# One joint sort of both images' rows for the second mixture of experts, in 88 tiles

### What does this kernel compute?

```python
logits = layernorm(x) @ gate_w + gate_b          # 16 experts
top 2 of softmax(logits), gates renormalised
y = sum over the 2 chosen e of gate_e * ((silu(t @ w1[e]) * (t @ w2[e])) @ w3[e])   # hidden width 256
```

### What does the change do?

Both images' rows go into one sorted list of 88 tiles. Of image 0, only the first 20 tiles (`J0`), all full tiles of one expert, are computed as image 0's; its other full tiles, 16 tiles that hold the rest of image 0's rows of each expert and are filled up with image 1's rows, and image 1's own tiles are computed behind image 1's scatter, 68 in all. Image 0's logits come from unnormalised rows as image 1's do, with one product in the dense stage (`LB 0`) and one beside `XZ 0` (`LZ 0`); its normed rows are all written by ScalarE, and its choice, prefix sums and slots (`RP 0`, `RS 0`) stand inside image 1's taps. The experts of the tiles are worked out in a phase of their own (`RJ`).

```diff
-    J = -(-((2 * NT + (P - 1) * EX[1]) // P) // RING) * RING
-    WORDS = J // RING
+    FULL = NB * 2 * NT // P
+    JB = ((2 * NT - (P - 1) * EX[1]) // P // RING * RING, 0)
+    JB = (JB[0], FULL + EX[1] - JB[0])
+    JT, J0, JC = sum(JB), JB[0], FULL - JB[0]
+    WORDS = [n // RING for n in JB]
...
-        xs_dram = [nc.dram_tensor(f"sorted_x{b}", (J * P, XR), fp32).ap() for b in range(NB)]
-        yt_dram = [nc.dram_tensor(f"returned{b}", (2 * NT + J * P, P), fp32).ap() for b in range(NB)]
+        xs_dram = nc.dram_tensor("sorted_x", (JT * P, XR), fp32).ap()
+        yt_dram = nc.dram_tensor("returned", (NB * 2 * NT + JT * P, P), fp32).ap()
...
-            *every(56, 2, groups("AN", "XL", 0)), (61, ("XC", 0)), (62, ("XCE", 0)), (62, ("GN", "XC", 0)), (65, ("GS", "XC", 0)), (67, ("GQ", "XC", 0)),
+            *every(56, 2, groups("AN", "XL", 0)), (61, ("XC", 0)), (62, ("XCE", 0)), (62, ("GN", "XC", 0)), (63, ("LB", 0, 0)), (64, ("LB", 0, 1)), (65, ("GS", "XC", 0)), (67, ("GQ", "XC", 0)),
...
-                  *taps(1, 0, 9), *groups("XZ", 0), *groups("AN", "XL", 1), *taps(1, 9, 24), *routing(1, 0), *taps(1, 24, 54),
-                  *choice(1, 0, 1, 6), ("GN", "XM", 1), ("KW", 6, "hc_ready", 2 * NB), ("GS", "XM", 1), ("RP", 0), ("GQ", "XM", 1), ("XMH", 1), ("RS", 0),
+                  *taps(1, 0, 9), *[(kind, 0, g) for g in range(NG) for kind in ("XZ", "LZ")], *groups("AN", "XL", 1), *taps(1, 9, 15),
+                  *normed("LR", 1, 0)[:3], ("RC", 1, 0, 0), ("RE", 1, 0), *groups("LT", "LR", 1, 0), *choice(1, 0, 1, 6), *taps(1, 15, 42), ("RP", 0), *taps(1, 42, 54),
+                  ("RS", 0), ("GN", "XM", 1), ("KW", 6, "hc_ready", 2 * NB), ("GS", "XM", 1), ("GQ", "XM", 1), ("XMH", 1), ("RJ", 0),
                   *[("XU", 1, n) for n in range(8)], ("GN", "XU", 1), ("KW", 30, "up_out", 8 * NB), ("GS", "XU", 1), ("GQ", "XU", 1), ("KW", 10, "up_out", 8 * NB), *groups("XUH", 1), *[(kind, 1, g) for g in range(NG) for kind in ("XZ", "LZ")],
-                  *normed("LR", 1, 1)[:3], ("RC", 1, 1, 0), ("RE", 1, 1), *groups("LT", "LR", 1, 1), ("KW", 34, "up_out", 8 * NB), *choice(1, 1, 1, 6), ("RP", 1), ("KW", 16, "up_out", 8 * NB), ("RS", 1),
+                  *normed("LR", 1, 1)[:3], ("RC", 1, 1, 0), ("RE", 1, 1), *groups("LT", "LR", 1, 1), ("KW", 34, "up_out", 8 * NB), *choice(1, 1, 1, 6), ("RP", 1), ("KW", 16, "up_out", 8 * NB), ("RS", 1), ("RJ", 1),
...
-            return ln[0] in ("LNA", "LR", "XL") and not (g % 2 == 0 and tuple(ln) in (("LNA", 0), ("LNA", 1), ("XL", 1), ("LR", 1, 0)))
+            return ln[0] in ("LNA", "LR", "XL") and not (g % 2 == 0 and tuple(ln) in (("LNA", 0), ("LNA", 1), ("XL", 1)))
...
-            last = b * (J // RING) + J // RING - 1
+            last = JT // RING - 1 if b else (EX[1] + 2 * NT // P) // RING - 1
...
+                joint = EX[1] // RING
+                tiles = q if b == 0 else FULL // RING + q if q < joint else J0 // RING + q - joint
...
+                    nc.gpsimd.tensor_scalar(TNR[b][:, :, P], HOME, float(2 * NT * b), None, ALU.add).then_inc(S("homes_set"), 1)
+                    nc.gpsimd.tensor_scalar(NEXT[b][:, :, 0], HOME, float(2 * NT * b + TG), None, ALU.add).then_inc(S("homes_set"), 1)
...
-                for j in range(J):
+                for j in range(JB[b]):
                     k = ring_turn(b, j // RING)[1]
                     if j % RING == 0:
-                        pool.wait_ge(S("tails_read"), b * (J // RING) + j // RING + 1)
-                    pool.wait_ge(S("y_ready"), b * J + j + 1)
-                    nc.gpsimd.indirect_dma_start(yt_dram[b], bass.IndirectOffsetOnAxis(ap=HOMES[b][:, j:j + 1], axis=0),
+                        pool.wait_ge(S("tails_read"), b * (J0 // RING) + j // RING + 1)
+                    pool.wait_ge(S("y_ready"), b * J0 + j + 1)
+                    nc.gpsimd.indirect_dma_start(yt_dram, bass.IndirectOffsetOnAxis(ap=HOMES[b][:, j:j + 1], axis=0),
...
-                    if (l, b) == (1, 1):
-                        dve.wait_ge(S("conv_logits"), 1)
-                        link(tt(RT[:, 0, 0:c], LGP[:, :], banks[7][:, 0:c], ALU.add))
-                        link(tt(row(0), row(0), over_e(ln_set(("LR", 1, 1))[:, 5, :]), ALU.mult))
+                    if l == 1:
+                        dve.wait_ge(S("conv_logits"), b + 1)
+                        link(tt(RT[:, 0, 0:c], LGP[b][:, :], banks[7][:, 0:c], ALU.add))
+                        link(tt(row(0), row(0), over_e(ln_set(("LR", 1, b))[:, 5, :]), ALU.mult))
                         link(tt(row(0), row(0), over_t(GB[:, :]), ALU.add))
                         link(nc.vector.tensor_reduce(v[0], row(0), AX, ALU.max))
                         tt(row(0), row(0), over_e(v[0]), ALU.subtract).then_inc(S("logit_shift"), 1)
...
+                over, base, delta, room, first_c, ids = (JS[:, k, 0:E] for k in range(6))
+                tmp = RT[:, 1, 0:c].rearrange("p (e t) -> p e t", t=TT)
                 nc.vector.tensor_copy(cnt, run_[:, :, TT - 1])
                 link(tt(tot, run_, tot, ALU.subtract))
 
-                tmp = RT[:, 1, 0:c].rearrange("p (e t) -> p e t", t=TT)
-                link(tt(tmp, cnt.unsqueeze(2).broadcast_to([P, E, TT]), T128.unsqueeze(1).broadcast_to([P, E, TT]), ALU.is_gt))
+                if b == 0:
+                    link(ts(over, cnt, float(P - 1), None, ALU.subtract))
+                else:
+                    link(tt(over, cnt, room, ALU.subtract))
+                link(tt(tmp, over.unsqueeze(2).broadcast_to([P, E, TT]), T128.unsqueeze(1).broadcast_to([P, E, TT]), ALU.is_gt))
                 link(nc.vector.tensor_reduce(nt, tmp, AX, ALU.add))
                 link(nc.vector.tensor_tensor_scan(en, ONE[:, 0:E], nt, 0.0, ALU.mult, ALU.add))
                 link(tt(st, en, nt, ALU.subtract))
-
-                link(nc.vector.scalar_tensor_tensor(RT[:, 4, 0:c].rearrange("p (t e) -> p e t", e=E), st.unsqueeze(2).broadcast_to([P, E, TT]),
-                                                    float(P), tot, ALU.mult, ALU.add))
-                link(tt(row(4), row(4), banks[6][:, 0:c].rearrange("p (t e) -> p t e", e=E), ALU.add))
+                if b == 0:
+                    link(ts(ids, JI[:, 0:E], float(FULL), None, ALU.add))
+                    link(ts(room, nt, float(P), None, ALU.mult))
+                    link(ts(base, st, float(P), None, ALU.mult))
+                    link(tt(delta, base, room, ALU.add))
+                    link(nc.vector.scalar_tensor_tensor(delta, ids, float(P), delta, ALU.mult, ALU.subtract))
+                else:
+                    link(nc.vector.scalar_tensor_tensor(delta, st, float(P), first_c, ALU.mult, ALU.add))
+
+                link(tt(row(4), tot.rearrange("p e t -> p t e"), banks[6][:, 0:c].rearrange("p (t e) -> p t e", e=E), ALU.add))
+                link(tt(row(1), row(4), over_t(room), ALU.is_ge))
+                link(tt(row(1), row(1), over_t(delta), ALU.mult))
+                link(tt(row(4), row(4), over_t(base), ALU.add))
+                link(tt(row(4), row(4), row(1), ALU.add))
                 for k in range(2):
                     link(tt(row(0), row(2 + k), row(4), ALU.mult))
                     link(nc.vector.tensor_reduce(v[2], row(0), AX, ALU.add))
@@ -1381,29 +1397,64 @@
                         link(ins)
                 ins.then_inc(S(f"routed{b}"), 1)
 
-                jh = J // 2
-                ej = EJ[:, 0:E * jh].rearrange("p (j e) -> p j e", e=E)
-                for hh in range(2):
-                    link(tt(ej, en.unsqueeze(1).broadcast_to([P, jh, E]), JI[:, hh * jh:(hh + 1) * jh].unsqueeze(2).broadcast_to([P, jh, E]), ALU.is_le))
-                    link(nc.vector.tensor_reduce(RT[:, 1, hh * jh:(hh + 1) * jh], ej, AX, ALU.add))
-                link(nc.vector.tensor_scalar_min(RT[:, 1, 0:J], RT[:, 1, 0:J], float(E - 1)))
-                er = RT[:, 1, 0:J].rearrange("p (g r) -> p g r", r=RING)
-                link(tt(er, er, POW.unsqueeze(1).broadcast_to([P, WORDS, RING]), ALU.mult))
-                link(nc.vector.tensor_reduce(RV4[:, 0:WORDS], er, AX, ALU.add))
-                nc.vector.tensor_copy(EPK[b][:, :], RV4[:, 0:WORDS]).then_inc(S(f"experts{b}"), 1)
+            def tile_experts(b):
+                E = EX[1]
+                cnt, nt, st, en = (RS[:, k, 0:E] for k in range(4))
+                over, base, delta, room, first_c, ids, full_late = (JS[:, k, 0:E] for k in range(7))
+
+                def ended(out, j):
+
+                    n = out.shape[1]
+                    ej = EJ[:, 0:E * n].rearrange("p (j e) -> p j e", e=E)
+                    link(tt(ej, en.unsqueeze(1).broadcast_to([P, n, E]), JI[:, j:j + n].unsqueeze(2).broadcast_to([P, n, E]), ALU.is_le))
+                    link(nc.vector.tensor_reduce(out, ej, AX, ALU.add))
+
+                def packed(values, to):
+
+                    n = to.shape[1]
+                    er = values.rearrange("p (g r) -> p g r", r=RING)
```

(98 more changed lines are left out.)

38 lines of the change are left out of this document (18 added, 20 removed).

### What does the profiler show before the change?

One profiled execution on the slowest core, in us unless ns is written; L12 is line 12 of the kernel. 1 busy time (PEld: TensorE's weight loads), 2 busy tenths in 40 slices (PEclk: granted clock), 3 DMA queues, 4 the chain that ended last, 5 costly groups with the idle time before them and its releaser, 6 DMA issues.

```text
span 709.3 us, 16510 instructions
## 1 busy us (share of the span) xinstructions
PE 578.8 (82%) x5612; PEld 487.9 (69%) x5613; DVE 357.1 (50%) x1036; ACT 356.1 (50%) x846; POOL 425.7 (60%) x484
## 2 busy tenths in 40 slices
PE   2577788779699999999999989896279999999900
PEld 2456677567377776677776667686279999999900
DVE  6987778655500612020013653578635565555523
ACT  4476687975563535751125524225046665666500
POOL 1677798755775686663342200067777777777771
PEclk9699999998788899999997879988679999999955
DMA  9452222211355453231490000011143333333536
GB/s 302 151 145 76 83 77 83 57 54 42 132 185 197 146 174 133 91 134 46 139 315 26 1 0 1 0 38 50 49 114 96 95 96 98 99 94 97 201 115 214
DMA packets 59041, 75.33 MB, mean 106 GB/s; under 512 B 9470, under 2 KB 49366, under 8 KB 58302
## 3 DMA queue, kind: packets, MB, share of 16 engines
q1 hardware_dynamic: 51614, 60.49, 27.5%
q0 software_dynamic: 5632, 11.62, 4.9%
q10 hardware_dynamic: 1728, 2.36, 0.9%
HBM read 57.96 MB, written 23.81 MB: 115 GB/s over the span
## 4 chain that ended last, share of the span: by engine, by line
PE 59%; POOL 12%; DVE 11%; issue 7%; ACT 7%; DMA 3%; SPq 0%; POOLq 0%; ACTq 0%; DVEq 0%
PE bank L829 13%; PE bank L791 9%; PE bank L895 8%; PE bank L774 8%; PE bank L840 6%; POOL gathered_or_att L573 3%; POOL padded_or_w L564 3%; POOL returned L644 3%; PE bank L860 2%; PE bank L319 2%; POOL gathered_or_att L582 2%; PE bank L726 2%; ACT normed L940 2%; PE bank L820 2%; DVE ln_stats L1126 2%
## 5 line engine op out<-in xcount | busy, mean ns | idle before, releaser
L608 POOL TENSOR_TENSOR padded_or_w<-padded_or_w,gathered_or_att 128x384 f32<-128x384 f32 x96 | 95.5, 1000 | 76.5 <-ACT padded_or_w L1014 73.0
L625 POOL DMA_INDIRECT sorted_x<-normed,slot x72 | 72.7, 1010 | 91.3 <-DVE slot L1379 69.8
L644 POOL DMA_INDIRECT returned<-gathered_or_att,home_of_slot x104 | 102.6, 987 | 31.7 <-issue 22.9
L1014 ACT ACTIVATE padded_or_w<-bank,moe_b 128x384 f32<-128x384 f32 x96 | 55.4, 579 | 102.8 <-PE bank L774 102.6
L791 PEld LDWEIGHTS bank<-moe_or_conv,padded_or_w 128*128 128x128 f32 x576 | 82.7, 202 | 32.1 <-issue 10.9
L791 PE MATMUL bank<-moe_or_conv,padded_or_w 128*128 128x128 f32 x576 | 86.0, 288 | 0.0
L774 PE MATMUL bank<-chan_major,moe_or_conv 128*128 128x384 f32 x192 | 83.4, 522 | 0.0
L1408 DVE TENSOR_TENSOR att_or_moe<-att_or_moe,bank 128x256 f32<-128x256 f32 x104 | 43.6, 420 | 58.3 <-ACT att_or_moe L1028 29.4
L664 PE MATMUL bank<-padded_or_w 64*64 64x64 f32 x1152 | 47.0, 232 | 27.2 <-issue 15.4
L664 PEld LDWEIGHTS bank<-padded_or_w 64*64 64x64 f32 x1152 | 41.0, 144 | 36.4 <-issue 36.4
L1028 ACT ACTIVATE att_or_moe<-bank 128x256 f32<-128x256 f32 x104 | 39.9, 383 | 49.0 <-PE bank L829 48.9
(11 more groups left out here) (195 smaller groups left out, 1135.2 us busy)
## 6 DMA issues: line engine op xcount, KB each, us to landing
gathered_or_att<-combine SPq DMA_DIRECT2D x24, 768.0 KB, 4.2
padded_or_w<-windows SPq DMA_DIRECT2D x192, 48.0 KB, 2.0
sorted_x<-in_pad_rows SPq DMA_DIRECT2D x26, 260.0 KB, 7.5
padded_or_w<-sorted_x SPq DMA_DIRECT2D x26, 260.0 KB, 3.1
padded_or_w<-in_moe_w SPq DMA_DIRECT2D x8, 512.0 KB, 5.3
qy<-returned SPq DMA_DIRECT2D x6, 384.0 KB, 5.0
out<-residual ACTq DMA_DIRECT2D x12, 192.0 KB, 2.1
normed<-returned SPq DMA_DIRECT2D x6, 384.0 KB, 5.3
```

What stands on the lines that cost most here:

```text
L608: nc.gpsimd.tensor_tensor(HB[n % DRING], HB[n % DRING], GB_[k % 3][:, n % 4, :], ALU.mult).then_inc(S("gated"), 1)
L625: nc.gpsimd.indirect_dma_start(xs_dram[b], bass.IndirectOffsetOnAxis(ap=POS[b][:, k, t:t + 1], axis=0), TNR[b][:, t, :], None).then_inc(S( ...
L644: nc.gpsimd.indirect_dma_start(yt_dram[b], bass.IndirectOffsetOnAxis(ap=HOMES[b][:, j:j + 1], axis=0), YR[k * RING + j % RING], None).then ...
L1014: nc.scalar.activation(HB[n % DRING], banks[HBANK[n % 2]][:, 0:DG], ACT.Gelu, bias=B1C[:, e:e + 1]).then_inc(S("gelu"), 1)
```

### What were the times without the change?

| what | value |
| --- | --- |
| median of three runs | 710.01 us |
| profiled execution, its own time | 711.12 us |
| its span in the trace | 709.3 us |
| mean granted TensorE clock | 0.901 |
| busy: TensorE, VectorE, ScalarE, GpSimd | 578.8, 357.1, 356.1, 425.7 us |

### What happened to the run time?

The edit saved 3.6% of the run time.

The changed kernel took 685.62 us (median of 4 runs, 682.4 to 690.58) against 711.46 us for the kernel before: a ratio of 0.9641, 95% interval 0.9562 to 0.9721. The profiled execution took 683.36 us and its span is 681.3 us, 28.0 us shorter than the span before. The forecast was 675 us, range 665 to 688. In all that follows, the medians take in every execution of a kernel and the ratios leave out those more than 1.5% above its fastest one.

The account below looks back on a forecast made before the run. GpSimd's indirect DMAs bound the kernel: image 1's scatter from 500 to 546.5 us, 88 returns to 659, 15.4 us to the end, 674.5 in the trace, 35 us less (20 returns, 14 queueing). Predicted 675 us, range 665 to 688.

Parts of the forecast that it names:

- the returns: GpSimd's indirect DMAs that return tiles: 88 of 1.28 us, 112.6 us, ending at 659; 16 fewer save 20 us.
- the queueing: Image 1's scatter on GpSimd no longer waits behind image 0's scatter, which saves 14 us.
- The bound was GpSimd's queue, not computing: From 464.5 us on, GpSimd never rests: 176 indirect DMAs x 1.30 us = 229 us; TensorE runs ahead at 1.44 us a tile.
- The scatter no longer queues: Image 0's scatter (46.5 us) moves into image 1's taps, ends near 495 us; image 1's starts once its slots are there.
- TensorE close behind GpSimd, its clock recovering: TensorE does 20 tiles, waits until about 552 us, then 68 x 1.44 = 98 us to 655; GpSimd ends last, by little.
- The one rival with a much slower end, 770 us: TensorE's clock stays at half through the 68 joint tiles: 2.9 us each, 197 us, end near 770; held unlikely, slower 0.02.
- image 1's slots (the row numbers that its scatter waits for) at 500 us: Image 1's slots come a little earlier than 503.7 us, taken as 500; its scatter then runs to 546.5.
- the logit matmuls and transposes taken out: Image 0's 36 logit matmuls (4.2 us on the chain) and its transposes go, so image 1's slots come a little earlier.
- the longer slot arithmetic: On the way to image 1's slots, the slot arithmetic grows by about 2 us.

### Why was the prediction right, and where it was short?

The main cause: the end of this kernel is set by GpSimd's unbroken queue of indirect DMAs, 1.30 us each, and the change takes 16 returns out of it and, with image 0's logits and slots worked out earlier, lets image 1's scatter start without queueing behind image 0's. Of the 28.0 us by which the trace became shorter, 20.5 lie between image 1's scatter and the end, and 11.2 ahead of it; 3.7 us went to a later start of the taps, no more than that start moves between runs of equal code.

The forecast was 35 us less, 20 from the returns and 14 from the queueing. The returns came as forecast; the part ahead of them gave 11.2 and not 14, and the taps started later. The median of 685.6 us is 10.6 us above the forecast: 6.8 us are the span (681.3 against 674.5), 2.3 us lie between the profiled execution and the median, and 1.5 us come from giving the forecast of the span as one of the time, which is 2 us longer in these executions.

**The bound was GpSimd's queue, not computing.** Forecast: 16 returns fewer are about 20 us. With all 104 tiles still computed and only 16 returns of padding left out of the kernel before, it took 699.4 us against 718.0, a ratio of 0.9728 (0.9625 to 0.983), and 177.1 us from image 1's scatter to the end. The changed kernel needs 175.8 and the kernel before 196.3. The joint sort alone, with image 0's routing left late, took 697.2 us and 175.9 us from the scatter to the end. So the saved computing was worth at most 1.3 us in that order of work, since TensorE was 21.0 us ahead of GpSimd. That lead is needed, though: with the 16 returns left out TensorE ended together with GpSimd, and in the changed kernel, where 68 tiles have to wait for image 1's scatter, it is done at 659.2 us, 6.4 us before the last return starts. The 16 tiles put back behind that scatter would take 23 us (an estimate, 1.45 us a tile as in the trace), and TensorE would then end last.

GpSimd needs about 1.30 us for each return in every kernel here: 0.99 us busy in the mean and 0.30 us to the next. The DMA engines were busy for 0.32 to 0.39 of the time between 560 and 600 us of the changed kernel, so they had room left. The Trainium skill, "DMA: Bandwidth & Descriptors", section "SWDGE vs HWDGE vs iDMA", says that for DMAs issued from GpSimd one of its cores runs a program that computes the descriptors. The trace agrees in so far as the issuing instruction keeps GpSimd busy, most often for 0.96 us; what it does in that time no run here shows.

**The scatter no longer queues.** Forecast: image 0's scatter ends near 495 us and image 1's starts when its slots are ready. It ended at 498 and the other started at 505.5, 0.8 us behind the last slot. With image 0's scatter held back until 477.8 us, image 1's slots were ready at 502.1 but its scatter started at 526.3, and the kernel took 704.2 us, 17 us more than the changed one. With the early routing alone, in 104 tiles, it took 702.3 us against 718.0, a gain of 15.7 us.

**TensorE close behind GpSimd, its clock recovering.** Forecast: a wait until about 552 us, then 68 tiles by 655. The wait ended at 557.0, with the scatter's 5 us of delay in it, and the tiles at 659.2; GpSimd's last return started at 665.6. The one rival with a much slower end, 770 us, was a clock that stays at half through all 68 tiles after TensorE has stood idle. It did not come. The granted clock was 0.63 over 540 to 560 us, in which TensorE mostly stood still, and 1.00 from 580 us on; only the first two tiles went at the slower rate. The changed kernel's windows (busy us and instructions of TensorE, its weight loads, VectorE, ScalarE and GpSimd; then the granted clock, DMA share, GB/s):

```profile
540.00:560.00 20.00, 4.15 (x22) 3.51 (x21) 1.56 (x4) 2.03 (x7) 15.43 (x17) 0.63 0.26 80
560.00:580.00 20.00, 20.00 (x172) 20.00 (x171) 11.47 (x35) 11.99 (x40) 15.12 (x17) 0.94 0.32 90
580.00:600.00 20.00, 20.00 (x181) 20.00 (x181) 11.01 (x34) 12.55 (x42) 15.43 (x16) 1.00 0.39 107
```

**The step that missed: image 1's slots (the row numbers that its scatter waits for) at 500 us.** They came at 504.8, and that is 4.8 us of the 6.8 us between the forecast span of 674.5 and the measured 681.3; the rest is 2 us in the start of the scatter, the scatter itself and the tail. Most of the 4.8 us is no fault of the reasoning: 3.7 us are the later start of the taps. Behind that start the forecast was 93.2 us, measured were 94.3, and 96.9 in the kernel before. In part that closeness is luck, as two errors nearly cancel. I had argued that the logit matmuls and transposes taken out would bring the slots forward by a few us. The taps' stretch became shorter by 9.9 us (from 45.8 to 35.9). But from the last tap to the last group-norm sum (a small matmul that adds up VectorE's statistics) it took 5.6 us longer (24.4 us against 18.8), and from there to the last slot 1.7 us longer. And a second execution of the changed kernel needed 97.4 us from the taps to the last slot, 3.1 us more than the first, so the 2.6 us gained from the taps to the last slot are no more than what this length differs between two executions.

The 5.6 us are two things. VectorE does image 0's slots ahead of the group norm, which begins 4.0 us after the last tap, not at once. The other 1.6 us are TensorE's work behind it, which went slower: 16 matmuls of the convolution in 5.6 us, not 4.5, and the fillers in 9.2, not 8.7. The granted clock was 0.50 in those 16 matmuls, where it had been 0.76, and TensorE had stood idle longer (4.3 us ahead of the first sum, against 0.4).

Thirty fillers (multiplications of the identity, there to keep TensorE's clock up) stand in front of the last sum and hold it back whatever VectorE does. Before, VectorE was busy with image 0's slots in that stretch and had its statistics ready at 470.5 us, 0.9 us before the sum; now it is ready at 465.3 and waits until 470.8. With 12 fillers the sum came 4.3 us sooner behind their start, nothing behind it was longer, and the median was 681.1 us against 687.2, in the direction of the trace though hardly beyond the noise of the two times. So 18 of the fillers held 4.3 us that the earlier routing could have given; the 4.0 us of VectorE's order was read from the trace and not tried.

The changed kernel's timelines show both, TensorE's (last taps, fillers, the last sum) and then VectorE's (the last cast of image 0's slots, the first statistics behind it, the last statistics, the sum copied):

```profile
440.35 6.04 PE L902 MATMUL bank<-moe_or_conv,toeplitz 128*128 128x288 f32 x24
...
461.58 9.38 PE L867 MATMUL bank<-consts 128*128 128x128 f32 x60 [0.59 <-ACT chan_major L1099]
470.80 0.28 PE L875 MATMUL bank<-gn_values,consts 128*128 128x2 f32 x2
```

```profile
450.30 0.17 DVE L1395 CAST slot<-route_rows 128x18 int32<-128x18 f32 x1
450.38 0.82 DVE L1494 BATCH_NORM_STATS2 gn_stats<-bank 128x6 f32<-128x288 f32 x2
...
465.15 0.16 DVE L1499 TENSOR_TENSOR gn_values<-gn_values 128x1 f32<-128x1 f32 x1
471.12 0.16 DVE L1501 COPY gn_values<-bank 128x2 f32<-128x2 f32 x1 [5.81 <-PE bank L875]
```

In the kernel before, the taps ended at 452.6 us, the statistics followed at once, and the wait for the last sum was 1.2 us:

```profile
435.98 16.60 PE L895 MATMUL bank<-moe_or_conv,toeplitz 128*128 128x288 f32 x60
...
471.37 0.28 PE L868 MATMUL bank<-gn_values,consts 128*128 128x2 f32 x2
```

```profile
452.62 0.83 DVE L1443 BATCH_NORM_STATS2 gn_stats<-bank 128x6 f32<-128x288 f32 x2 [6.68 <-PE bank L895]
...
470.30 0.16 DVE L1448 TENSOR_TENSOR gn_values<-gn_values 128x1 f32<-128x1 f32 x1
471.69 0.16 DVE L1450 COPY gn_values<-bank 128x2 f32<-128x2 f32 x1 [1.23 <-PE bank L868]
```

The Trainium skill, "TensorE: Matmul & The Clock Gate", section "Part 2: What happens when you issue a matmul", says that matmuls stay in program order and only weight loads are pulled ahead. This trace agrees: the sum's input was ready at 465.3 us and the sum ran at 470.8, at the end of the fillers.

**The bookkeeping of the joint sort.** I counted about 2 us for the longer slot arithmetic. It costs more: with early routing and no joint sort, image 1's scatter started 89.2 us behind the start of the taps, with it 95.0 us, as image 0's slots stand on that path too (3.3 us) and not only image 1's (2.0 us). So the early routing by itself brings the scatter forward by 17.0 us, and the joint sort takes 5.8 of them back.

### What carries over to other kernels?

When one engine issues without a pause up to the end, count its instructions from the last point where it waited: here the end came 196 us behind image 1's scatter with 104 returns and 175 to 177 us with 88. Then look how far the next engine is behind: TensorE was 21.0 us ahead of the last return before the change and had nothing left of it when 16 returns were taken out alone, so that computing would have set the end next. A change that makes an engine's input ready earlier is worth only what the work in program order behind it lets through; look for fixed fillers and for one engine's side work placed ahead of the chain, since both were hidden before by the very wait that the change removes. When a part is forecast from a kernel that has both parts, take out what the other part costs as well.

### What was not expected of the hardware?

Executions of the same order of work can be many microseconds apart before the changed stage begins: the taps of image 1 started at 408.1, 410.5, 413.8 and 419.7 us in four of them. So a difference of some 10 us between single spans says little, while lengths between two marks within one stage agree better. The taps' stretch of the same order took 35.4 to 35.9 us at a granted clock of 0.93 to 0.94 and 39.1 us at 0.85, and from image 1's scatter to the end it took 174.8 to 175.9 us in all five kernels and executions with the joint sort.

The first fillers (multiplications of the identity that are to keep TensorE's clock up) cost the most. In the second execution of the changed kernel, 30 fillers (60 instructions) took 9.2 us: the first 21 instructions 4.5 us at a granted clock of 0.50, the other 39 4.7 us at 0.94. With 12 fillers the 24 instructions took 4.95 us at 0.53. So taking out 60% of the fillers gave back 46% of their time, and the clock was 1.00 over the 12.8 us behind the sum all the same.
